# Moving DMA transposes, a layer norm and a bias around the seam between attention and FFN

## What was changed

Four things change. The transposes of W1 are issued in the last block's output projection, ahead of the residual load of chunk 2, instead of behind the projection. The layer norm of the last block's chunks 2 and 3 is moved behind the first FFN block's W1 stage, with its stores and the bf16 copy. `x1T` of the first block is loaded ahead of the transposes of W2, and `x1T` of each further block right behind the W1 stage of the block before. The bias b1 is no longer added by a product of one row (128 of them in all); it is loaded at the start as columns of `b1c` by 32 DMAs of 128 x 4 bytes, issued by GpSimd ahead of its first x loads, and added by the eviction.

```diff
+    b1c = alloc("b1c", [128, 32], F32)
...
+        for oc in range(32):
+            sch.add(g, lambda e, oc=oc: e.dma_start(
+                b1c[:, oc:oc + 1],
+                AP(b1h, oc * 128, [[1, 128], [1, 1]])), sWG[4], 16)
...
             for tc in range(4):
+                if b == NB - 1 and tc == 2:
+                    sch.w(s, sPVC, NB * QTB * NGQ)
+                    sch.w(s, sQS, sch.v(sQS))
+                    sch.w(s, sG, wp[("a2dup", NB * QTB - 1)][1])
+                    for dc in range(8):
+                        sch.add(s, lambda e, dc=dc: e.dma_start_transpose(
+                            WqT1[:, dc * 4096:dc * 4096 + 4096],
+                            AP(wqt1h, dc * 128, [[1024, 4096], [1, 128]])), sWQ1, 16)
...
+                    gq = b == NB - 1 and tc < 2
+                    weng = g if gq else s
+                    xsem = sXW3 if gq else sX1W[tc % 2]
...
+                if b < NB - 1 or tc < 2:
+                    emit_ln1()
+                else:
+                    deferred_ln.append(emit_ln1)
...
+        for b in range(NB):
+            if b == 0:
+                emit_x1t(0)
+            if b == 0:
+                W(s, ("outproj", NB - 1))
+                sch.w(s, sQS2, sch.v(sQS2))
+                for oc in range(32):
+                    sch.add(s, lambda e, oc=oc: e.dma_start_transpose(
+                        WqT2[:, oc * 1024:oc * 1024 + 1024],
+                        AP(wq2h, oc * 128, [[4096, 1024], [1, 128]])), sWQT, 16)
...
-                sch.add(t, lambda e, oc=oc: e.matmul(
-                    ps_pv[oc % 2][:, :], b1_rows[0:1, oc * 128:oc * 128 + 128],
-                    ones512[0:1, :], start=True, stop=False), None)
                 for dc in range(8):
...
-                        start=False, stop=(dc == 7)), sTT if dc == 7 else None)
+                        start=(dc == 0), stop=(dc == 7)), sTT if dc == 7 else None)
...
-                ev = sch.add(v, lambda e, oc=oc: e.tensor_scalar_max(
-                    hT[:, oc * 512:oc * 512 + 512], ps_pv[oc % 2][:, :], 0.0), sVE)
+                ev = sch.add(v, lambda e, oc=oc: e.tensor_scalar(
+                    hT[:, oc * 512:oc * 512 + 512], ps_pv[oc % 2][:, :],
+                    b1c[:, oc:oc + 1], 0.0, ALU.add, ALU.max), sVE)
...
             mark(("w1done", b), sTT)
+            if b + 1 < NB:
+                emit_x1t(b + 1)
+            if b == 0:
+                for f in deferred_ln:
+                    f()
```

More of the change, by code:

```diff
@@ L138, in build_nc @@
     outb = alloc("outb", [128, 1024], F32)
-    b1_rows = alloc("b1_rows", [1, 4096], BF16)
     FFN_END = off[0]
@@ L174, in build_nc @@
         sCB = [E(nc.semaphore(f"sCB{i}")) for i in range(4)]
+        sXW3 = E(nc.semaphore("sXW3"))
         sTS = E(nc.semaphore("sTS"))
@@ L221, in build_nc @@
                 AP(sr, 0, [[1024, 1], [1, 1024]])), sWG[4], 16)
-        wp[("w_wo",)] = wp[("w_bo",)] = wp[("w_b2",)] = (sWG[4], 64)
+        for oc in range(32):
+            sch.add(g, lambda e, oc=oc: e.dma_start(
+                b1c[:, oc:oc + 1],
+                AP(b1h, oc * 128, [[1, 128], [1, 1]])), sWG[4], 16)
+        wp[("w_wo",)] = wp[("w_bo",)] = wp[("w_b2",)] = wp[("w_b1c",)] = (sWG[4], 36 * 16)
         mark("prologue_g", sG)
@@ L349, in emit_qstep @@
                 qstate["last_qv"] = f"qv_{i}"
+        deferred_ln = []
         gidx_of = lambda b, qt, gg: (b * QTB + qt) * NGQ + gg
@@ L567, in build_nc @@
             for tc in range(4):
+                if b == NB - 1 and tc == 2:
[6 more added lines that the diff above has]
+                            AP(wqt1h, dc * 128, [[1024, 4096], [1, 128]])), sWQ1, 16)
+                    wp[("wqt1",)] = (sWQ1, sch.v(sWQ1))
                 if b > 0 or tc >= 2:
@@ L617, in build_nc @@
                     mark(("outproj", b), sTT)
[L618 to L648, removed]
+                def emit_ln1(b=b, tc=tc):
+                    sl = (tc % 2) * 1024
+                    if b > 0 or tc >= 2:
+                        bb, tt = (b, tc - 2) if tc >= 2 else (b - 1, tc + 2)
+                        W(v, ("x1w", bb, tt))
+                    sch.add_sync(v, lambda e, sl=sl: e.reduce_sum(
+                        negsum[:, :], s1[:, sl:sl + 1024], AX.X, negate=True), sVE)
+                    sch.add_sync(v, lambda e: e.tensor_scalar_mul(
+                        negmean[:, :], negsum[:, :], 1.0 / 1024.0), sVE)
+                    sch.add_sync(v, lambda e, sl=sl: e.tensor_scalar(
+                        s1[:, sl:sl + 1024], s1[:, sl:sl + 1024],
+                        negmean[:, :], None, ALU.add), sVE)
+                    sch.add_sync(v, lambda e, sl=sl: e.scalar_tensor_tensor(
+                        x1[:, sl:sl + 1024], s1[:, sl:sl + 1024], 1.0,
+                        s1[:, sl:sl + 1024], ALU.mult, ALU.mult,
+                        accum_out=varsum[:, :]), sVE)
+                    lv = sch.add(v, lambda e: e.tensor_scalar(
+                        vareps[:, :], varsum[:, :], 1.0 / 1024.0, LN_EPS,
+                        ALU.mult, ALU.add), sVE)
+                    sch.w(sc, sVE, lv)
+                    sch.add_sync(sc, lambda e: e.activation(uln[:, :], vareps[:, :], AF.Ln), sSC)
+                    sr = sch.add(sc, lambda e: e.activation(
+                        rstd[:, :], uln[:, :], AF.Exp, scale=-0.5), sSC)
+                    sch.w(v, sSC, sr)
+                    x1v = sch.add(v, lambda e, sl=sl: e.tensor_scalar(
+                        x1[:, sl:sl + 1024], s1[:, sl:sl + 1024],
+                        rstd[:, :], None, ALU.mult), sVE)
+                    gq = b == NB - 1 and tc < 2
+                    weng = g if gq else s
+                    xsem = sXW3 if gq else sX1W[tc % 2]
+                    sch.w(weng, sVE, x1v)
+                    xw = sch.add(weng, lambda e, b=b, tc=tc, sl=sl: e.dma_start(
+                        AP(x1scrh, (b * 512 + tc * 128) * 1024, [[1024, 128], [1, 1024]]),
+                        x1[:, sl:sl + 1024]), xsem, 16)
+                    wp[("x1w", b, tc)] = (xsem, 32 if gq else xw)
@@ L649, in build_nc @@
+                if b < NB - 1 or tc < 2:
+                    emit_ln1()
+                else:
+                    deferred_ln.append(emit_ln1)
                 emit_qstep()
                 emit_qstep()
[L651 to L655, removed]
+            if b < NB - 1:
+                sch.w(g, sX1W[0], wp[("x1w", b, 2)][1])
+                sch.w(g, sX1W[1], wp[("x1w", b, 3)][1])
+                sch.add(g, lambda e, b=b: e.dma_start(
+                    AP(x1bfh, b * 524288, [[1024, 512], [1, 1024]]),
+                    AP(x1scrh, b * 524288, [[1024, 512], [1, 1024]])), sCB[b], 16)
@@ L660, in build_nc, with emit_x1t @@
         ATT_T = sch.v(sTT); ATT_V = sch.v(sVE); ATT_G = sch.v(sG); ATT_S = sch.v(sS)
[L662 to L685, removed]
+        def emit_x1t(b):
             sch.w(s, sCB[b], 16)
@@ L688, in build_nc @@
                 W(s, ("outproj", NB - 1))
+                W(s, ("s1evac", NB - 1, 3))
             if b > 0:
@@ L695, in build_nc @@
             wp[("x1T", b)] = (sX1T, sch.v(sX1T))
+        for b in range(NB):
[8 more added lines that the diff above has]
+                        AP(wq2h, oc * 128, [[4096, 1024], [1, 128]])), sWQT, 16)
+                wp[("wqt",)] = (sWQT, sch.v(sWQT))
             for oc in range(32):
@@ L699, in build_nc @@
                 W(t, ("wqt1",))
-                if b == 0 and oc == 0:
-                    sch.w(t, sXB1, 16)
                 if oc >= 2:
@@ L718, in build_nc @@
                     W(v, ("w2done", b - 1))
-                ev = sch.add(v, lambda e, oc=oc: e.tensor_scalar_max(
-                    hT[:, oc * 512:oc * 512 + 512], ps_pv[oc % 2][:, :], 0.0), sVE)
+                if b == 0 and oc == 0:
+                    sch.w(v, sWG[4], 36 * 16)
+                ev = sch.add(v, lambda e, oc=oc: e.tensor_scalar(
+                    hT[:, oc * 512:oc * 512 + 512], ps_pv[oc % 2][:, :],
+                    b1c[:, oc:oc + 1], 0.0, ALU.add, ALU.max), sVE)
                 wp[("hevac", b, oc)] = (sVE, ev)
             mark(("w1done", b), sTT)
+            if b + 1 < NB:
[3 more added lines that the diff above has]
+                    f()
+                bb = NB - 1
+                sch.w(g, sX1W[0], wp[("x1w", bb, 2)][1])
+                sch.w(g, sX1W[1], wp[("x1w", bb, 3)][1])
+                sch.add(g, lambda e: e.dma_start(
+                    AP(x1bfh, bb * 524288, [[1024, 512], [1, 1024]]),
+                    AP(x1scrh, bb * 524288, [[1024, 512], [1, 1024]])), sCB[bb], 16)
             for tsub in range(4):
@@ L728, in build_nc @@
                 else:
-                    W(s, ("s1evac", NB - 1, 3))
+                    sch.w(s, sX1W[0], wp[("x1w", NB - 1, 2)][1])
+                    sch.w(s, sX1W[1], wp[("x1w", NB - 1, 3)][1])
                 ld = sch.add(s, lambda e, b=b, tsub=tsub: e.dma_start(
@@ L761, in build_nc @@
                 xsl = (tsub % 2) * 1024
```

(5 more changed lines are left out.)

## The computation

```python
x = layernorm(x + attn(x))        # 16 heads of 64, softmax over 8192 columns in reshaped blocks
gamma = mean(abs(W))              # for W1 [4096,1024] and W2 [1024,4096]
Wq = clip(round(W / (gamma + 1e-5)), -1, 1)
h = relu(x @ Wq1.T + b1)
x = layernorm(x + h @ Wq2.T + b2)
```

## Baseline

| what | value |
|---|---|
| time, median of 3 runs | 3653.06 us |
| profiled execution, its own time | 3655.55 us |
| its span on the slowest core | 3654.0 us |
| PE (TensorE) busy | 2800.9 us, 77% |
| ACT (ScalarE) busy | 1948.1 us, 53% |
| DVE (VectorE) busy | 908.1 us, 25% |
| first product of the last output projection starts | 2897.4 us |
| first FFN product starts | 3063.0 us |

### Profiler output for the unedited kernel

How to read it: one execution, slowest core, us unless ns; L and a number is a source line. 1 busy time by engine, 2 the same in 40 slices (tenths; PEclk the granted TensorE clock), 3 DMA queues, 4 the chain that set the end, 5 groups by cost and what they waited for, 6 DMA issues and landing times.

```text
span 3654.0 us, 40957 instructions; the slowest of 8 cores (3642.0 to 3654.0 us)
## 1 busy us (share of the span) xinstructions
PE 2800.9 (77%) x12192; PEld 895.2 (25%) x12192; DVE 908.1 (25%) x1371; ACT 1948.1 (53%) x2307; POOL 135.8 (4%) x249
## 2 busy tenths in 40 slices
PE   2899999448999992289999940789999704987978
PEld 0222222112222220022222210222222201323323
DVE  1222222321222223222322233222111211322323
ACT  0299999104999990029999920089999500000000
POOL 1000000000000000000000000000000000000000
PEclk9899999768999995589999975789999857988989
DMA  7311111251111112341111123502000075001011
GB/s 110 58 36 42 42 42 41 71 91 33 41 42 42 42 51 77 75 64 42 58 59 59 59 67 92 75 22 59 16 7 7 17 148 94 35 24 58 12 47 41
DMA packets 170954, 191.59 MB, mean 52 GB/s; under 512 B 112240, under 2 KB 128640, under 8 KB 170624
## 3 DMA queue, kind: packets, MB, share of 16 engines
q1 hardware_dynamic: 141824, 159.42, 17.3%
q0 software_dynamic: 28928, 29.56, 4.8%
HBM read 125.93 MB, written 37.88 MB: 45 GB/s over the span
## 4 chain that ended last, share of the span: by engine, by line
ACT 43%; PE 22%; issue 11%; DMA 10%; DVE 7%; SPq 4%; another core or an unknown queue 2%; ACTq 1%; DVEq 0%; POOL 0%; POOLq 0%
ACT PT L514 43%; PE ps_pv L710 7%; PE ps_sb L748 6%; PE ps_pv L428 4%; DMA Wch<-W 3%; DMA x_bf<-x 1%; SPq L666 1%; SPq L674 1%; PE ps_pv L706 1%; DMA x_tc<-x 1%; PE ps_tr L469 1%; ACTq L29 1%; SPq L692 1%; PE ps_pv L527 1%
## 5 line engine op out<-in xcount | busy, mean ns | idle before, releaser
L514 ACT ACTIVATE PT<-ps_sb 128x1024 bf16<-128x1024 f32 x2048 | 1889.1, 1107 | 86.6 <-PE ps_sb L506 84.9
L527 PE MATMUL ps_pv<-PT,VsT 128*65 128x512 bf16 x2048 | 828.7, 405 | 20.8 <-ACT PT L514 20.8
L501 PE MATMUL ps_sb<-Qd,Kd 64*128 64x512 bf16 x2048 | 758.6, 375 | 78.0 <-ACT PT L514 70.1
L506 PE MATMUL ps_sb<-Qd,Kd 64*128 64x512 bf16 x2048 | 786.2, 389 | 0.0
L532 PE MATMUL ps_pv<-PT,VsT 128*65 128x512 bf16 x2048 | 778.8, 380 | 0.0
L540 DVE RECIPROCAL rec_sb<-ps_pv 1x512 f32<-1x512 f32 x64 | 214.5, 3352 | 873.4 <-PE ps_pv L532 873.0
L501 PEld LDWEIGHTS ps_sb<-Qd,Kd 64*128 64x128 bf16 x2048 | 185.0, 93 | 927.6 <-issue 927.6
L782 ACT ACTIVATE uln<-vareps 128x1 f32<-128x1 f32 x16 | 3.2, 203 | 690.6 <-DVE vareps L778 690.6
L527 PEld LDWEIGHTS ps_pv<-PT,VsT 128*65 128x65 bf16 x2048 | 221.2, 108 | 514.3 <-issue 514.3
L710 PE MATMUL ps_pv<-x1T,WqT 128*128 128x512 bf16 x1024 | 249.2, 387 | 0.0
L384 PE MATMUL ps_tr<-eye,x_bf 128*128 128x128 bf16 x128 | 32.2, 265 | 268.8 <-DMA x_bf<-x 237.0
(11 more groups left out here) (90 smaller groups left out, 1321.5 us busy)
## 6 DMA issues: line engine op xcount, KB each, us to landing
Wch<-W SPq DMA_DIRECT2D x128, 512.0 KB, 3.7
Qd<-Qtm SPq DMA_DIRECT2D x32, 256.0 KB, 6.0
Kd<-Qtm SPq DMA_DIRECT2D x32, 256.0 KB, 6.0
rec_bc<-recscr POOLq DMA_DIRECT2D x64, 128.0 KB, 2.8
x_tc<-x SPq DMA_DIRECT2D x16, 512.0 KB, 3.7
x1scr<-x SPq DMA_DIRECT2D x16, 512.0 KB, 2.9
wqt<-qout SPq DMA_DIRECT2D x64, 128.0 KB, 1.7
wq<-qout SPq DMA_DIRECT2D x64, 128.0 KB, 2.1
```

What stands on the lines that cost most here:

```text
L501: sch.add(t, lambda e, cc=cc, qt=qt, hh=hh: e.matmul(ps_sb[:, hh:hh + 512], Kd[0:64, cc * 128:cc * 128 + 128], Qd[0:64, qt * 512:qt * 512 ...
L506: ts = sch.add(t, lambda e, cc=cc, qt=qt, hh=hh: e.matmul(ps_sb[:, hh + 512:hh + 1024], Kd[64:128, (cc + 1) * 128:(cc + 1) * 128 + 128], Q ...
L514: ex = sch.add(sc, lambda e, gg=gg: e.activation(PT[:, (gg % 4) * 1024:(gg % 4) * 1024 + 1024], ps_sb[:, (gg % 2) * 1024:(gg % 2) * 1024 + ...
L527: sch.add(t, lambda e, pg=pg, qtg=qtg: e.matmul(ps_pv[qtg % 2][0:65, :], VsT[:, (2 * pg) * 65:(2 * pg) * 65 + 65], PT[:, (pg % 4) * 1024:( ...
```

## Forecast, written ahead of the run

Behind attention SP's queue was taken to set the end, with engines idle for 110 us and DMA engines full. The sum was 3653 - 84 - 45 - 31 + 13 = 3506 us, range 3465 to 3560 for 8 times in 10.

## Timing with the edit

Faster: a run takes 5.0% less time than it did.

The changed kernel is faster: its time is 0.9502 of the time before, 95% interval [0.9489, 0.9515]. That is 182 us off 3653.84 us (the median of ten runs before). The runs counted lie between 3467.7 and 3474.8 us; the median of all ten runs of the changed kernel is 3529.48 us, because half of them ran with a die at a lower clock, and the ratio leaves those out. The profiled execution took 3471.57 us.

A forecast was written before the change was run, and what follows sets the result against it.

The forecast's parts named there:

- seam, attention's end to first W1 product: Behind attention: W1's transposes start with the last output projection, so W1 starts near 2979 instead of 3063 us, 84 us earlier.
- x1T of the next block early: Between FFN blocks: idle TensorE falls from 19 us to about 4 us, held by VectorE's layer norm; 45 us saved.
- bias products removed: W1 stages: 32 of 288 products are for the bias, one ninth of 71 us, 7.9 us each, 31 us in all.
- column loads of b1 at the start: Kernel start: 32 new loads ahead of the first x loads; issues hide beneath weight loads, small packets are charged 13 us.
- the place of W1's transposes: SP's queue behind attention: issued to start with the projection, they end near 2950 us, with residual loads landing about 2954.
- The strongest rival: Kernel start: b1 loads take 11.6 us each in sequence, 371 us, 321 past the weights; about 3814 us; slower given 0.08.
- The deferred layer norm: First FFN block: moved out of the output projection, it hides beneath W2; no cost charged.
- The bias in the eviction: W1 stages: the eviction that adds b1 stays hidden; no cost charged.

## Afterwards

### Why the prediction was right, and which term was mis-sized

The direction and the range (3465 to 3560 us) were right; the changed kernel takes about 3470 us and the prediction said 3506 us, so the time lies near the low end of the range. The mechanism was right too, and not by errors that cancelled: every term missed to the same side. The main cause of the gain is idle TensorE taken away by the order of DMA issues in SP's in-order queue: 93 us between the end of attention and the first FFN product (165.8 us before, 72.4 us after) and 47 to 49 us between the FFN blocks. About 50 us more come from the 128 bias products that are gone. Some 7 us are given back at the start.

| term | predicted | measured | how |
|---|---|---|---|
| seam, attention's end to first W1 product | -84 | -93 | the two traces |
| of it, W2's transposes behind x1T | | -44 to -50 | put back alone: traces, ratio |
| of it, layer norm deferred and W1's transposes early | | -35 | both put back together |
| of it, the rest | | -13 | what is left of the traces' 93 |
| x1T of the next block early | -45 | -47 to -49 | put back alone |
| bias products removed | -31 | -46 to -54 | one-row product put back; 128 x 0.425 us |
| column loads of b1 at the start | +13 | +5 to +8 | first and last attention products, 8 cores |

Point by point:

- The seam was priced right in kind. Its chain of steps (W1's transposes, the residual loads, the last evictions, x1T) came out in that order and took 72.4 us where 82 had been forecast; 6.5 us of the difference is W1's transposes, in 45.6 us instead of 52.05. The largest term that one move alone carries is W2's transposes: with them ahead of the first x1T again the kernel took 3516.1 us, 45 us more by the medians and 50 by the ratio, and the first W1 product came 44 us later behind attention's end. They cost nothing where they now lie, beneath the first W1 stage, which at 58.9 us is long enough for their 49.1 us.
- The prediction gave the rest of the seam to the place of W1's transposes, issued so that they start with the projection. That place alone is not the reason. With them issued behind the residual loads, but with the layer norm still deferred, the time did not change (3473.7 us). What held them before was the stores of x1 in the same queue, each behind a layer norm. With that layer norm back in the projection alone the span grew by 17 us, with both back the time grew by 35 us. Either move frees the queue; the deferral does it fully. The remaining 13 us or so of the seam's 93 were not tried apart. The part of the change left over is the stores of chunks 0 and 1, which went from SP's to GpSimd's queue: with both moves undone but these stores still moved, W1's transposes started 9.5 us sooner behind attention's end than in the kernel before (46.2 and 55.7 us).
- Between blocks the prediction said 19 us of idle TensorE would shrink to about 4 us. The trace shows 4.31 us left, for VectorE's layer norm. With x1T loaded late again, 19.5 to 21.0 us came back in each gap and the kernel took 49 us more (47 by the medians).
- The step that failed is the bias. It was priced as one ninth of the W1 stage's 71 us, as if all products cost the same: 7.9 us a stage, 31 us in all. The W1 stage in fact went from 71.7 to 58.9 us, the group period from 2.15 to 1.725 us. A one-row product put back costs 46 us, the same product with 128 rows 22 us. So half of the bias's cost is the change of the row count within the group: the timeline shows the weight loads on both sides of the one-row product starting together with their products (0.42 and 0.23 us of idle time before them), where with 128 rows each load starts one product earlier. An even share per instruction is wrong where one instruction breaks the pipeline.
- The charge of 13 us for the column loads of b1 at the start was too high. The first transposed x block came at 59.1 to 59.8 us on the eight cores before and at 63.4 to 65.7 us after, 5 us by the medians, and attention's last score product was 7.9 us later by the medians. The column loads, 128 x 4 bytes each, are mostly hidden behind the weights. The strongest rival, 11.6 us for each load one after another, did not come: all 32 landed within 48.8 us of their issue. Whether these loads alone make the 5 to 8 us was not tried; the trace's chain leads through them.
- The deferred layer norm costs nothing that shows: the period that holds it is 122.3 us, the next two 120.8 and 121.9 us. The bias in the eviction makes it 750 instead of 691 ns, hidden beneath 1.725 us of products.

The parts sum up: 93 us at the seam, 47 to 49 between blocks and 46 to 54 for the bias, less 5 to 8 us at the start, are 178 to 191 us, and 182 us were measured. The runs with parts put back are known to some 5 to 14 us each, so the sum can't be told closer than that.

### What to carry to other kernels

Where one in-order queue issues loads for the next stage and stores of this one, ask which wait stands in front of each load: a store behind a layer norm held 8 MB of transposes here. Issue what the next engine needs first (x1T) and what it needs a stage later (W2) second. Two reorderings that free the same wait can cost little when one is undone (2 and 20 us here) and more together (36 us), so they must be tested together. Fold a one-row bias product into the eviction, and price it by the group period on both sides, not by its share of the instructions.

### What the runs showed of the hardware

- A product of one row between products of 128 rows takes 0.425 us of the group's time; one of 128 rows takes 0.215 us, the slot of every other product.
- Transposes of W2 (49.1 us of them) beneath a running W1 stage leave it untouched: 58.9 us with them (DMA share 0.89), and with the transposes done before it the stage took about the same, 59.0 us from its first product to W2's first (3023.57 to 3082.59 us on core 0 with W2's transposes ahead of x1T).
- 32 loads of 128 x 4 bytes took 17.07 us of GpSimd's issue time and landed 39.0 to 48.8 us after their issue, behind the weights. With them the kernel's first transposed x block came 5 us later.
- x1T's transposes (1 MB) took 15.7 to 19.0 us where the bf16 copy of x1 in DRAM (1 MB) ran beside them, and 10.0 to 10.8 us where it did not (kernel before, changed kernel, both moves undone).
